# Column-split routing products, idle products and a fourth early gather in a two-block metaformer kernel

## What was changed

Each product of the logits and of the inverse table becomes four, each with 32 of the 128 stationary columns, written to its own 32 partitions of the result. Eight fp32 products of the identity with itself, into a bank that nothing reads, follow the table on TensorE. Four gathers are issued ahead in place of three.

```diff
             for hf in range(2):
                 K = HALF + (hf and biased)
-                ins = pe.matmul(c.ps[:, LOGIT_BANK, i * E:(i + 1) * E], c.tT[0:K, hf, i * P:(i + 1) * P], gw[0:K, hf, :],
-                                start=(hf == 0), stop=(hf == 1))
+                for r in range(0, P, 32):
+                    ins = pe.matmul(c.ps[r:r + 32, LOGIT_BANK, i * E:(i + 1) * E], c.tT[0:K, hf, i * P + r:i * P + r + 32],
+                                    gw[0:K, hf, :], start=(hf == 0), stop=(hf == 1), skip_group_check=True)
...
-    INV_BANK = 6
+    INV_BANK, IDLE_BANK = 6, 7
...
-            ins = pe.matmul(c.ps[:, self.INV_BANK, 0:self.NT], self.hot_row[:, i, :], self.hot_col[:, i, :],
-                            start=(i == 0), stop=(i == I - 1))
+            for r in range(0, P, 32):
+                ins = pe.matmul(c.ps[r:r + 32, self.INV_BANK, 0:self.NT], self.hot_row[:, i, r:r + 32], self.hot_col[:, i, :],
+                                start=(i == 0), stop=(i == I - 1), skip_group_check=True)
         ins.then_inc(self.placed, 1)
+        for n in range(8):
+            pe.matmul(c.ps[:, self.IDLE_BANK, 0:P], c.ident[:, :], c.ident[:, :], start=True, stop=True)
...
-        for t in range(3):
+        for t in range(self.SLOTS):
             gather(t)
         for t in range(self.NT):
-            if t + 3 < self.NT:
-                gather(t + 3)
+            if t + self.SLOTS < self.NT:
+                gather(t + self.SLOTS)
             g.wait_ge(y_out, t + 1)
```

## The program it belongs to

```python
# first block: each expert takes at most C = 256 tokens
router_probs = softmax(xf @ router_w);  expert_index = argmax(router_probs)
position_in_expert = cumsum(expert_mask, axis=0) * expert_mask      # over the tokens
expert_mask = expert_mask * (position_in_expert < C)
h = gelu(einsum('ecd,edm->ecm', expert_inputs, w1) + b1)
expert_outputs = gelu(einsum('ecm,emd->ecd', h, w2) + b2)
# second block: no limit
expert_idx = argmax(softmax(xt @ gate_w + gate_b))
y = gelu(xt @ w1[e] + b1[e]) @ w2[e] + b2[e]                        # of the token's own expert
```

## Where the time went without the edit

| | us |
|---|---|
| median of three runs | 765.95 |
| lowest and highest | 765.41, 766.38 |
| the profiled execution | 768.76 |
| its span | 767.0 |
| TensorE busy in the span | 586.0 (76%) |
| VectorE, ScalarE, GpSimd busy | 316.5, 266.4, 207.5 |

### One profiled run, no edit

The page is one execution under the profiler, slowest core; times in us unless marked ns, Lnnn a source line. Parts: engine busy times, 40 slices in busy tenths (PEclk is TensorE's granted clock), DMA queues, the critical chain, the costliest instruction groups (busy, mean ns, idle before and its releaser), DMA issues. The chain is left out here.

```text
span 767.0 us, 28796 instructions
## 1 busy us (share of the span) xinstructions
PE 586.0 (76%) x12756; PEld 522.5 (68%) x12756; DVE 316.5 (41%) x832; ACT 266.4 (35%) x606; POOL 207.5 (27%) x266
## 2 busy tenths in 40 slices
PE   4986920169987889767999828999967579999982
PEld 3764720168877767657999816888857569899972
DVE  5444777126555434441111163678754501111102
ACT  4343420014434433221222223566643034434412
POOL 5334540001117730001334300223222023344320
PEclk9995875559995555556999955799985559999997
DMA  4000110300008580300111025910002001111115
GB/s 114 2 0 14 47 31 8 75 4 0 0 0 317 148 195 3 113 1 21 32 43 42 27 88 150 337 58 2 3 1 83 1 21 37 38 40 39 37 33 164
DMA packets 32168, 45.41 MB, mean 59 GB/s; under 512 B 4723, under 2 KB 25460, under 8 KB 32100
## 3 DMA queue, kind: packets, MB, share of 16 engines
q1 hardware_dynamic: 25044, 35.19, 15.2%
q0 software_dynamic: 4768, 7.87, 3.7%
q10 hardware_dynamic: 2288, 1.40, 0.8%
HBM read 30.46 MB, written 10.32 MB: 53 GB/s over the span
## 5 line engine op out<-in xcount | busy, mean ns | idle before, releaser
L1095 PE MATMUL ps<-xTb,w1sb 96*128 96x128 f32 (+1 forms) x552 | 68.3, 282 | 0.0
L1095 PEld LDWEIGHTS ps<-xTb,w1sb 96*128 96x128 f32 (+1 forms) x552 | 66.4, 198 | 0.1
L545 PE MATMUL ps<-KV,Xp 32*32 32x32 f32 x1632 | 19.4, 204 | 51.8 <-DVE Xp L644 50.9
L545 PEld LDWEIGHTS ps<-KV,Xp 32*32 32x32 f32 x1632 | 17.7, 115 | 55.8 <-issue 55.8
L155 PE MATMUL ps<-ident,XN 128*96 128x128 f32 x96 | 27.5, 425 | 28.5 <-DVE XN L130 28.5
L1105 PE MATMUL ps<-W,hTb 128*128 x276 | 48.5, 326 | 0.0
L1175 DVE TENSOR_TENSOR yob<-ps,b2b 128x192 f32<-128x192 f32 x23 | 8.2, 358 | 95.8 <-PE ps L1105 95.8
L1095 PE MATMUL ps<-xTa,W 97*128 97x128 f32 (+1 forms) x384 | 47.3, 281 | 0.0
L1095 PEld LDWEIGHTS ps<-xTa,W 97*128 97x128 f32 (+1 forms) x384 | 46.0, 197 | 0.1
L1147 ACT ACTIVATE hTb<-ps 128x768 f32<-128x768 f32 x23 | 18.6, 810 | 76.3 <-PE ps L1095 76.3
L1452 POOL TENSOR_TENSOR sc<-sc,wsm 128x768 f32<-128x768 f32 x16 | 23.5, 1471 | 78.3 <-DVE wsm L1538 78.3
(11 more groups left out here) (281 smaller groups left out, 1341.8 us busy)
## 6 DMA issues: line engine op xcount, KB each, us to landing
W<-in_L_ffn_w SPq DMA_DIRECT2D x32, 576.0 KB, 17.6
A<-row SPq DMA_DIRECT2D x16, 102.0 KB
tT<-in_x SPq DMA_DIRECT2D x16, 96.0 KB, 3.7
b2b<-in_L_ffn_b SPq DMA_DIRECT2D x2, 768.0 KB, 17.1
y_a<-zeros SPq DMA_DIRECT2D x1, 1536.0 KB
xn_a<-XN SPq DMA_DIRECT2D x4, 384.0 KB, 2.5
XN<-y_a SPq DMA_DIRECT2D x4, 384.0 KB, 4.6
xn_b<-XN SPq DMA_DIRECT2D x4, 384.0 KB, 3.5
```

Source lines behind the costliest of these rows:

```text
L545: ins = pe.matmul(out[sl(r), h], Xp[sl(r), s, slot(h), :, :].rearrange("p e m -> p (e m)"), kv[sl(r), s, :, h, :], start=True, stop=True)
L1095: ins = pe.matmul(c.ps[:, self.H_BANK + 2 * s + f // 3, (f % 3) * P:(f % 3 + 1) * P], w1, self.xT[0:K, s, hf, :], start=(hf == 0), stop=(h ...
```

## A guess before measuring

TensorE was taken to set the end in one chain: logits loop, table, first gather's wait, expert tiles. Gathers 6, split 8 and clock 2 made 16 us off 766, so 750 us, 8 in 10 between 741 and 759.

## Timing with the edit

| | before | after |
|---|---|---|
| median, us | 766.16 (765.41 to 766.80, 4 runs) | 738.53 (736.25 to 740.78, 4 runs) |
| profiled execution, us | 768.76 | 736.25 |
| its span, us | 767.0 | 734.4 |
| mean granted clock | 0.777 | 0.790 |

A forecast was written before the change was run, and what follows sets the result against it.

The forecast's parts named there:

- three gains: Both routing blocks: stalled gathers 6 us, narrower logits and table products 8 us, earlier clock rise 2 us; faster 0.90.
- the split of the routing products: Logits loops and tables, both blocks: four 32-column records replace one of 128 columns, estimated to save 8 us in all.
- the cost of a 32-column record at half clock: Logits and table products: 38 ns a record, 0.15 us for four, from the attention's 19 ns at full clock.
- The logits loops: Routing logits on TensorE: the split was estimated to take 1.5 us off each loop.
- The tables: Inverse table on TensorE: the split was estimated to take 2.5 us off each table.
- The stalls of the gathers: Expert tiles: TensorE's waits beyond the first gather, some 5.6 and 1.7 us, mostly behind scatters; 6 us off.
- The clock: First up products: work in the wait raises the clock sooner, up to 2.4 us a block, counted as 2 us in all.
- The feared way to slower: Logits and table: fixed cost per 32-column load, four take 0.30 us, adding about 23 us, so 781 us; slower 0.06.

## Looking back

### Why the prediction was right in direction and wrong in size

The forecast was 750 us, between 741 and 759, from three gains: 6 us from a fourth gather, 8 us from the split, 2 us from idle products. Measured were 738.5 us, below the range. The three gains are the right ones; the sizes of the first two were not.

**The main cause is the split of the routing products.** Put alone into the kernel before, it took 769.5 us to 753.0 us; with everything else of the change kept and the split taken out, the kernel took 757.9 us, 18 us more by the ratios (2.8 us of it, in the traced execution, a clock that did not rise). In the trace of the full change it is 8.6 us in the two logits loops and 9.1 us in the two tables, 17.7 us where the forecast had 8.

**The step that failed is the cost of a 32-column record at half clock.** The forecast took the attention's records of the same form, 19 ns at the full clock with 64 moving columns, doubled that to 38 ns for the 0.50 clock, and so had 0.15 us for four in place of 0.16 (logits) and 0.22 us (table). At these prices the split gives 2.2 us a table and 0.7 us a logits loop, 5.7 us in both blocks; it was put at 8 us, since fewer moving columns might cost less. Measured at the 0.50 clock were 0.90 us for the last 48 logits records, 19 ns each with the last one's tail in it, so 0.08 us for four. The doubled price was wrong: a record with 64 moving columns at one clock, over three column groups, was taken as the price of a record at another, with 8 to 23 moving columns over four groups. Which of these differences makes the records so much cheaper was not isolated. The logits loops gained 8.6 us in place of 3, though each tile's two transposes beside the logits took 0.10 us more.

**Four narrow records are cheaper for two reasons, and the runs part them for the table.** With the same narrow records taken in another order, eight records one after the other in the same column group took 33 ns each, 0.13 us for four against 0.22 us for the whole one: narrow records are cheaper by themselves. Taking the groups in turns brought it to 19 ns or less, as VectorE's pace is in that figure. The Trainium skill, "TensorEngine Tiling (Array Packing)", section "Tiling Modes", says that different tiles can load weights and multiply in parallel; the 33 against 19 ns of the table agree. They do not prove it: the eight in a row also add into the same place of the result, which no run parted from the group. For the logits, with runs of four records, the order made no such difference (22 against 21 ns), so their gain is not shown to need it.

**The tables gained 9.1 us in place of 5, and could not gain more.** A table of 2.44 us keeps step with VectorE's one-hot tiles and ends before VectorE's own next steps do, and the chain of waits went over to VectorE. Any still faster table would bring nothing here.

**The stalls of the gathers: mechanism right, term too small, 10.2 us in place of 6.** The forecast counted the time that TensorE sat idle behind gathers. With three gathers put back into the changed kernel the idle time grew by 3.5 us in the second block, but the tile loop by 5.9 us, and the kernel took 9.9 us more by the ratios. The kernel before shows the same in the starts of its transposes (TensorE, second block):

```profile
649.54 0.40 PE L1077 MATMUL ps<-ident,xdb 128*96 128x128 f32 x2 [0.32 <-DMA xdb<-xn_b,sourceb]
...
655.00 0.39 PE L1077 MATMUL ps<-ident,xdb 128*96 128x128 f32 x2 [0.43 <-DMA xdb<-xn_b,sourceb]
...
659.87 0.38 PE L1077 MATMUL ps<-ident,xdb 128*96 128x128 f32 x2
```

The step to the stalled tile is 5.46 us and the next one, without a stall, 4.87 us: 0.59 us lost for 0.43 us of idle time. On the chain a stalled tile's transposes took 0.40 us, against 0.22 us when tiles follow without a wait; that cost comes with each stall and stands in no idle column. With three gathers put back it makes 1.4 of the missing 2.4 us, at eight stalls. Most of the rest lies in tiles that began up to 0.2 us late with no idle time shown. The fourth gather's whole tile of lead, 4.85 us from tile to tile after the change, was enough to end every stall but those of the first two tiles.

**The clock: 3.4 us in place of 2 in the traced execution, but not the same in each.** The idle products brought the clock from 0.50 to 1.00 by their end. What followed differed: in one execution of the changed kernel the first up products ran 2.84 us in the first block and 4.47 in the second, in another 4.47 and 2.84, and with the narrow records in the other order 4.30 and 5.32. In three traced kernels without idle products (before, the split alone, the change without them) they took 4.3 to 5.3 us. From the first transposes to the first bias add, both blocks together, these three took 24.1, 23.1 and 24.7 us, and four traced executions with split and idle products 20.7, 20.7, 20.6 and 23.7 us. That is about 2.5 us less on average, so the 2 us of the forecast was a fair size. The measured time without the idle products, ratio 0.9631 against 0.962, does not show it. The Trainium skill, "TensorE: Matmul & The Clock Gate", section "What's actually happening", has the throttled clock as the default and activity as what releases it; the rise from 0.50 to 1.00 during the idle products agrees, but behind the unsplit table the same products left the clock at 0.50.

**The feared way to slower did not come.** Serial loads with a fixed cost would have made four records 0.30 us. Even the slowest order that was run, eight in a row in one group, has 0.13 us.

Not settled: how much of the idle products' 2.5 us the measured time keeps, what sets the pace of a 32-column record, and why four records in a row in a group cost no more while eight do.

### What to carry to other kernels

When a product has few moving columns and 128 stationary ones, split its stationary side into column groups and take the groups in turns; price it from records with the same moving count and at the same clock, and look what comes onto the chain when it is gone (here VectorE). When a loop stalls on a transfer that is issued behind another tile's result, take the steps from tile to tile with and without a stall from the trace (5.46 and 4.87 us here), not the idle time, as the size of the gain. The idle products of this kernel delayed nothing because a wait of 4.1 us had room for their 3.8 us; whether the clock rises with them, and how long it then holds, has to be looked up in more than one execution.

### What the runs showed of the hardware that was not expected

- The clock fell back while the first up products ran: from 1.00 to 0.50 at about 600.3 us, 0.7 us after they began, behind waits of 0.59 and 1.38 us, and it was back at the full clock only near their end (4.47 us for products that take 2.84 us at the full clock). In another execution it held through waits of 1.57 and 1.38 us.
- The same idle products did not raise the clock behind the unsplit table: the granted clock was still 0.50 after them in both blocks, the transposes behind them took 0.63 us, and the first up products 4.26 us in the first block and 5.33 us in the second.
- Eight records in a row in one column group cost 33 ns each with 16 and with 23 moving columns alike, so the moving columns were not what set that pace.
